# GNN kernel: the sums of the pair ahead start behind the first counting step of a pair instead of the third

## The edit

TensorE's turns in pairs 2 to 23 are steps 0, then 1 to 3, then 4 to 6, each turn followed by a third of the sums of the pair before. Before they were steps 0 to 2, 3 and 4, 5 and 6. Pair 1 keeps the old turns, and so does the last pair (24), which has four steps. The steps, their matmuls and the program of the other engines are the same.

```diff
 SHORT = 3
-TURNS = [(0, 3), (3, 5), (5, 7)]
+TURNS = [(0, 1), (1, 4), (4, 7)]
+SECOND_TURNS = [(0, 3), (3, 5), (5, 7)]
 LAST_TURNS = [(0, 2), (2, 3), (3, 4)]
...
                 for u in range(1, NU):
-                    for i, (lo, hi) in enumerate(TURNS if u < NU - 1 else LAST_TURNS):
+                    for i, (lo, hi) in enumerate(SECOND_TURNS if u == 1 else TURNS if u < NU - 1 else LAST_TURNS):
                         third = 2 * NW * i // len(TURNS), 2 * NW * (i + 1) // len(TURNS)
                         for k in range(lo, hi):
                             count(u, k)
```

## The program it belongs to

```python
def _gin_conv(x, src, dst, Wa, ba, Wb, bb):
    agg = jax.ops.segment_sum(x[src], dst, num_segments=N)
    h = x + agg
    h = jax.nn.relu(h @ Wa + ba)
    return h @ Wb + bb
...
edge_index = jnp.stack([src, dst])
h = jnp.maximum(_layernorm(x, axis=-1), 0.0)
x = x + _L0_gnn_ref(h, edge_index, ...)   # two _gin_conv, relu between
h = jnp.maximum(_layernorm(x, axis=-1), 0.0)
x = x + _L1_gnn_ref(h, edge_index, ...)   # MLP on messages, segment_sum, MLP on [h, z]
return x
```

## The kernel as it stood

| | before |
|---|---|
| median of 3 runs | 902.21 us (902.04 to 905.65) |
| the profiled execution, its time | 905.28 us |
| its span in the profile | 903.5 us |
| PE (TensorE matmul) busy | 855.4 us, 95% |
| DVE (VectorE) busy | 675.0 us, 75% |
| ACT (ScalarE) busy | 519.6 us, 58% |
| POOL (GpSimd) busy | 423.3 us, 47% |
| granted TensorE clock, mean | 0.995 |

### One profiled run, no edit

The page is one execution under the profiler, slowest core; times in us unless marked ns, Lnnn a source line. Parts: engine busy times, 40 slices in busy tenths (PEclk is TensorE's granted clock), DMA queues, the critical chain, the costliest instruction groups (busy, mean ns, idle before and its releaser), DMA issues.

```text
span 903.5 us, 25393 instructions
## 1 busy us (share of the span) xinstructions
PE 855.4 (95%) x11292; PEld 701.1 (78%) x11292; DVE 675.0 (75%) x665; ACT 519.6 (58%) x726; POOL 423.3 (47%) x282
## 2 busy tenths in 40 slices
PE   0589999999999999899999999999999999999998
PEld 0269999999999999677777777777778866677776
DVE  7899999999999994673665465565555777777785
ACT  2776776777666663564454545545455655555544
POOL 5898888889875000415455235511010144444532
PEclk9989999999999999999999999999999999999999
DMA  4025544454334434324433443443432567788774
GB/s 114 18 84 162 157 138 130 139 156 153 114 123 152 145 117 132 130 69 136 143 112 113 124 121 123 123 130 98 139 97 82 160 195 218 224 239 239 233 220 113
DMA packets 81856, 126.85 MB, mean 140 GB/s; under 512 B 10160, under 2 KB 58544, under 8 KB 81616
## 3 DMA queue, kind: packets, MB, share of 16 engines
q1 hardware_dynamic: 78608, 121.98, 44.8%
q0 software_dynamic: 3136, 3.22, 1.8%
HBM read 84.22 MB, written 40.94 MB: 139 GB/s over the span
## 4 chain that ended last, share of the span: by engine, by line
PE 53%; DVE 2%; ACT 1%; DMA 1%; issue 1%; POOL 1%; DVEq 0%; ACTq 0%; POOLq 0%
PE net_ps_hi L1420 15%; PE net_ps_lo L1420 15%; PE net_ps_hi L1440 6%; PE net_ps_lo L1440 6%; PE net_ps_mt L1365 5%; PE net_ps_ft L1365 2%; DMA net_raw<-edge_counts 1%; ACT net_wide L1237 1%; PE net_ps_check L1458 1%; POOL net_wide L905 1%; PE net_ps_hi L1365 1%; PE net_ps_lo L1365 1%; PE net_ps_mt L1470 1%; DVE net_wide L905 0%; DVE net_first L1029 0%
## 5 line engine op out<-in xcount | busy, mean ns | idle before, releaser
L1420 PE MATMUL net_ps_hi<-net_wide,net_first 128*128 128x512 f32 (+2 forms) x637 | 246.8, 390 | 0.0
L1420 PE MATMUL net_ps_lo<-net_wide,net_first 128*128 128x512 f32 (+2 forms) x637 | 238.9, 378 | 0.0
L1237 ACT ACTIVATE net_wide<-net_raw 128x3584 fp32r<-128x3584 uint8 (+2 forms) x64 | 193.6, 3024 | 77.9 <-PE net_ps_lo L1420 47.4
L905 DVE CAST net_wide<-net_raw 128x3584 fp32r<-128x3584 uint8 (+2 forms) x90 | 201.3, 2246 | 39.8 <-PE net_ps_lo L1440 14.5
L344 DVE TENSOR_TENSOR build_hot_lo<-build_grid_lo,build_keys_t 128x4096 bf16<-128x4096 bf16 x98 | 222.6, 2278 | 0.0
L650 PE MATMUL build_ps_out<-build_parts_row,build_cnts 128*128 128x194 bf16 x2401 | 213.8, 248 | 0.1
L491 ACT ACTIVATE build_cnts<-build_ps_cnt 128x980 uint16<-128x980 f32 (+2 forms) x173 | 151.7, 910 | 84.1 <-PE build_ps_cnt L634 84.0
L650 PEld LDWEIGHTS build_ps_out<-build_parts_row,build_cnts 128*128 128x128 fp8e4 x2401 | 197.3, 98 | 3.1 <-issue 0.3
L275 POOL DMA_INDIRECT edges<-in_edges,build_start_i x49 | 134.1, 2738 | 28.1 <-DVE build_start_i L339 15.9
L1420 PEld LDWEIGHTS net_ps_hi<-net_wide,net_first 128*128 128x128 f32 x637 | 119.7, 188 | 28.1 <-issue 7.5
L1420 PEld LDWEIGHTS net_ps_lo<-net_wide,net_first 128*128 128x128 f32 x637 | 119.9, 188 | 23.1 <-issue 2.6
(11 more groups left out here) (198 smaller groups left out, 747.8 us busy)
## 6 DMA issues: line engine op xcount, KB each, us to landing
net_raw<-edge_counts SPq DMA_DIRECT2D x154, 448.0 KB, 3.9
edge_counts<-build_cnts SPq DMA_DIRECT2D x168, 224.0 KB
net_raw<-edge_counts SPq DMA_DIRECT2D x14, 336.0 KB, 3.3
net_raw<-edge_counts SPq DMA_DIRECT2D x14, 224.0 KB, 2.6
xres<-in_x SPq DMA_DIRECT2D x1, 1568.0 KB, 6.7
out<-xres SPq DMA_DIRECT2D x11, 128.0 KB, 4.2
build_rows<-in_dst_rows,build_row_i POOLq DMA_INDIRECT x49
edges<-in_edges,build_start_i POOLq DMA_INDIRECT x49, 4.7
```

The costliest lines, as they stand in the source:

```text
L905: return issue(expanded[e % WIDE_RING][:, 0:n, :, :].rearrange("p w a d -> p (w a d)"), raw[e % RAW_RING][:, 0:n, :, :].rearrange("p w a d ...
L1237: expand(act, lambda to, x: nc.scalar.activation(to, x, ACT.Identity), e).then_inc(grown["act"], 1)
L1420: last = nc.tensor.matmul(ps[(b + 1) % 2][:, 0:n * P], first[:, c, lo:lo + H], expanded[e % WIDE_RING][:, 0:n, k, :], start=(c == 0), stop ...
```

## Timing with the edit

The kernel now needs 2.5% more time.

| | before | after |
|---|---|---|
| median, runs side by side | 904.18 us (8 runs, 902.04 to 906.05) | 926.51 us (8 runs, 925.30 to 927.88) |
| span of the profiled execution | 903.5 us | 926.1 us |
| first and last start of a summing matmul in build | 57.9 and 363.2 us | 57.7 and 384.7 us |
| what follows, to the end of the span | 540.3 us | 541.4 us |

The change made the kernel slower: 1.0248 times, 95% interval 1.0234 to 1.0262, or +22.3 us. The two spans differ by 22.6 us, and 21.7 of it lie in build: (384.7 - 57.7) - (363.2 - 57.9).

A forecast was written before the change was run, and what follows sets the result against it. From 80 to about 350 us VectorE (one-hots) and TensorE were taken to bind together. Stalls of 23.5 us less 4.7 of vanished waits gave +18.8: 902.2 + 18.8 = 921.0 us, 80% range 913 to 926.

The forecast's parts named there:

- The rival: In the follow-up runs, pairs with the new turns: the turns themselves cost time, leaving it at 918 us or more.
- Which wait ends last, and where: Transposition of keys ahead of the fourth step: TensorE arrives after 1.12 us, distances are ready only after 2.24 us.
- The stall of 1.12 us in each of 21 pairs, 23.5 us: Pairs 2 to 22, at the transposition: TensorE stalls 1.12 us a pair for ScalarE's distances, 23.5 us in all.
- The waits for one-hots vanish, -4.7 us: Pairs with the new turns: starting with one counting step removes nearly all 4.7 us of TensorE's waits for one-hots.
- Nothing is added for TensorE's own order: TensorE in the regrouped pairs: the change removes no work, and the sum has no term for the new order.
- The clock behind build: Passage from build to the next stage: the prediction's sum has no term for the clock.
- The gain forecast for the other side, about 2 us: Pairs with the new turns: if distances are early enough, only one-hot waits vanish, bounded at about 2 us: 900 us.

## Review

### Why the prediction was right on the mechanism and too low on the time

**The main cause.** The change took away the third of the sums that had lain between the third and the fourth counting step, and with it the time in which ScalarE wrote the key distances that the transposition ahead of the fourth step needs. TensorE now stalls there in each of 21 pairs, for 1.14 to 1.22 us, 24.5 us in all. The loss is 22.3 us (904.18 to 926.51 us, ratio 1.0248, interval 1.0234 to 1.0262). Writing the distances one copy earlier, with TensorE's program untouched, took the changed kernel to 1.0004 times the kernel before (0.9993 to 1.0014); moving the transposition one step later, behind a third of the sums, took it to 1.0007 times (0.9996 to 1.0018). The rival, that the turns of one, three and three cost TensorE by themselves, would have left both runs at 918 us or above, and they took 904.5 and 904.9.

**Which wait ends last, and where: right.** The prediction read from the timeline that the distances follow the second step's copy by program order, and that TensorE would now arrive first. The trace after shows 23 waits of the transposition for them where there were two.

**The stall of 1.12 us in each of 21 pairs, 23.5 us: right in count, a little small in size.** The matmul rows show 1.14 to 1.18 us in most of these pairs, 24.5 us in all. TensorE's weight loads, which come first after a wait, show more (this row has two further waits, which the kernel before had as well):

```profile
PEld build_ps_cnt L610 <- ACT build_cnts L492: 28.2, 23, 1.3
```

Less the 2.4 us that the same row had before, these are 25.8 us. The sum had taken the transposition to start the moment the distances ended; it starts 0.15 us later.

**The waits for one-hots vanish, -4.7 us: they did, and were undersized.** For the weight loads these waits went from 10.3 us to 4.2, so 6.1 us and not 4.7. The matmul rows understate a wait, as a matmul's modelled end reaches into the gap. In the kernel before one transposition followed the last after 12.32 us where nothing held TensorE, and after 12.88 us where one-hots did, 0.56 more, and the matmul row of that wait said 0.39.

**Nothing is added for TensorE's own order: wrong.** This is the step that failed. The prediction said that the change removes no work and put no further cost into its sum. But the new order costs TensorE time even where it never waits. With the new turns and the distances early, one transposition followed the last after 12.53 us, against 12.32 us in the kernel before: 0.21 us a pair, 4.4 us in 21 pairs. With the distances early this is hidden, as a pair of one-hots takes VectorE longer (12.88 us before); in the changed kernel TensorE sets the pace at 13.73 us and more, and it counts in full. In the old order the middle turn began with the transposition, which uses all 128 rows of the array as the sums do; now all three turns begin with counting, which uses 64, and the transposition stands between counting steps. Each start of counting behind sums has a gap of 0.16 us in the weight loads. These rows are of the kernel before and of the kernel after:

```profile
PEld build_ps_cnt L634 <- issue: 8.8, 51, 0.6
```

```profile
PEld build_ps_cnt L635 <- issue: 12.3, 73, 0.6
```

Of the 22 gaps more, 3.5 us, 21 stand at such starts, one a pair. With the distances early a gap of 0.04 us stands at the start of the transposition behind counting; in the kernel before, where it starts behind sums, there is none. The Trainium skill, "TensorEngine Tiling (Array Packing)", section "Key Properties", says that a change of tiling mode drains TensorE. The gaps stand at just such changes and agree with it, though no run here changed the rows alone.

**The clock behind build: also without a term.** At the passage from build to the next stage, behind the same short waits as before, the granted clock fell to 0.50 for some microseconds, where it had stayed at 1.00:

```profile
390.00:392.00 2.00, 2.00 (x10) 1.95 (x10) 0.04 (x1) 0.65 (x1) 1.87 (x6) 0.50 0.98 398
```

The part behind build is 1.1 us longer in this execution, 541.4 against 540.3 us. Its mean clock over the whole span was 0.992. The fall alone takes about 0.004 off this mean. Three of the other seven executions of the changed kernel had a mean of 0.997 or 0.998, which leaves no room for it, and took 925.30 to 926.54 us. So the fall does not come with the change each time.

**The sum again.** From the transposition in pair 1 to that in pair 22 are 21 intervals, 266.6 us before and 289.2 us after. Before, they exceed 21 x 12.32 us by 7.9 us, which one-hots and a few shorter gaps had cost. After, they exceed 21 x 12.53 us by 26.1 us, the stalls. So 26.1 + 4.4 - 7.9 = +22.6 us, and less 0.9 us ahead of and behind these pairs it is the 21.7 us by which build grew. With 1.1 us behind build and 0.2 us less ahead of it, 21.7 + 1.1 - 0.2 makes the 22.6 us between the spans. Against the prediction's +18.8 us the stalls were 2.6 us dearer, the order cost 4.4 us in place of nothing, and the vanished waits gave 3.2 us more. By the medians the loss of 22.3 us was forecast 3.5 us short. It was also put on top of 902.2 us, and the kernel before took 904.18 us in the runs beside the changed one, 2.0 us more. The two together carried 921 to 926.5, half a microsecond beyond the upper end of the range, 926.

**The gain forecast for the other side, about 2 us: not there.** If nothing stalled, the prediction had put the time at 900. With the stalls gone and nearly all waits for one-hots gone too, both repaired kernels (transposition later, distances earlier) equal the one before within their intervals. This points to VectorE, which is full again in most of build, here in the kernel with the transposition later and in the one with the distances earlier (window, us, busy us of PE, PEld, DVE):

```profile
240.00:280.00 40.00, 39.09 (x1154) 37.14 (x1147) 40.00 (x28) 27.32 (x51) 28.10 (x7) 1.00 0.41 130
```

```profile
240.00:280.00 40.00, 40.00 (x1106) 37.75 (x1104) 40.00 (x30) 28.57 (x58) 27.77 (x8) 1.00 0.43 135
```

It starts its last block of one-hots at 344.6 and 347.0 us against 346.1 before, and the last sum of build starts 16.1 us behind that in either, against 17.0 before. A wait of an engine for the one that paces it can vanish and buy only what it lags behind.

### What to carry to other kernels

When work is regrouped on one engine, list what each group had hidden: here a chain of copy, distances and signal, 2.35 us long and on another engine, had the time of two counting steps and of 2.9 us of sums, and the new order left it the two steps alone, 1.1 us. Read that chain from the timeline, from the first matmul of the step that starts it to the start of the operation that needs it, and give every signal between engines its own term. Give a term, too, to each new change of kind on the regrouped engine, from the gap that its rows show at such a change: here 0.21 us a pair. The cure may lie in the other engine's order and cost nothing: one block of ScalarE's moved up took back all 22 us.

### What the runs showed of the hardware

Stalls do not cost in proportion. With 1.18 us of stall in a period of 13.76 us the granted clock stayed at 1.00. With the distances written one copy later than in the changed kernel there were nine stalls of 2.8 us and twelve of 2.0 us, and the clock fell to 0.50 behind each of the nine and behind six of the twelve. The stalls grew by 24.4 us and the time by 48.45, from 926.51 to 974.96 us; the mean granted clock of 0.93 over 373.5 us makes up the difference by an estimate of 26 us. The Trainium skill, "TensorE: Matmul & The Clock Gate", section "HAM oscillation — how this bites in real kernels", describes a loop in which each wait throttles the array again, so that every next block starts at the lower clock. Its waits are for DMA and last about 3 to 5 us. The trace with the late distances shows the same loop behind shorter waits, and not behind every one: behind one stall of 2.8 us a third of the sums took 4.37 us in place of 2.94.
